# Weighing the decays of two head pairs by one VectorE instruction

**Profile.** The page is one execution under the profiler, slowest core; times in us unless marked ns, Lnnn a source line. Parts: engine busy times, 40 slices in busy tenths (PEclk is TensorE's granted clock), DMA queues, the critical chain, the costliest instruction groups (busy, mean ns, idle before and its releaser), DMA issues.

```text
span 1085.8 us, 47657 instructions
## 1 busy us (share of the span) xinstructions
PE 955.8 (88%) x20374; PEld 563.1 (52%) x20374; DVE 850.2 (78%) x1362; ACT 780.4 (72%) x1520; POOL 350.1 (32%) x391
## 2 busy tenths in 40 slices
PE   4899888899888988898899989998899989799995
PEld 2455545555454544554555545554555545458862
DVE  5689787888977887888889878987698877775464
ACT  3788787887778877878878788887789876433331
POOL 8611131131221401311313223113123123575375
PEclk9899999999999999999999999999999999899997
DMA  3403101100111101011001011011011002256631
GB/s 76 152 16 101 33 16 36 42 17 15 23 35 34 38 3 33 17 36 43 17 15 32 25 34 38 3 35 34 17 42 37 15 15 81 62 144 171 155 76 40
DMA packets 111754, 50.36 MB, mean 46 GB/s; under 512 B 85752, under 2 KB 104504, under 8 KB 111544
## 3 DMA queue, kind: packets, MB, share of 16 engines
q1 hardware_dynamic: 98072, 41.54, 14.8%
q0 software_dynamic: 3072, 3.15, 1.1%
q10 hardware_dynamic: 10400, 2.62, 1.1%
HBM read 24.66 MB, written 10.49 MB: 32 GB/s over the span
## 4 chain that ended last, share of the span: by engine, by line
PE 50%; issue 17%; ACT 14%; DVE 12%; POOL 4%; DMA 1%; SPq 0%; ACTq 0%; DVEq 0%; POOLq 0%
PE ybank L1121 9%; PE ring L1026 8%; PE ring L1101 4%; PE ring L1060 4%; ACT em L1493 3%; PE oss L1136 3%; PE ring L1046 3%; DVE em L1939 3%; PE ring L978 2%; PE ring L1037 2%; PE oss L1139 2%; POOL xs L656 2%; DVE yt L1946 2%; POOL zs L656 2%; ACT gs L1575 2%
## 5 line engine op out<-in xcount | busy, mean ns | idle before, releaser
L1939 DVE TENSOR_TENSOR em<-em,gs 128x1536 f32<-128x1536 f32 (+1 forms) x192 | 300.3, 1583 | 11.5 <-ACT em L1493 10.7
L1493 ACT ACTIVATE em<-ring 128x512 f32<-128x512 f32 x480 | 248.8, 598 | 25.2 <-PE ring L1101 20.9
L1121 PE MATMUL ybank<-em,xdt 64*32 64x64 f32 (+1 forms) x12288 | 180.1, 237 | 26.5 <-issue 25.3
L1121 PEld LDWEIGHTS ybank<-em,xdt 64*32 64x32 f32 x12288 | 150.5, 105 | 88.1 <-issue 60.4
L597 POOL TENSOR_TENSOR ysq<-yg 128x512 f32<-128x512 f32 x72 | 84.5, 1173 | 279.3 <-DVE yg L1959 279.3
L1101 PE MATMUL ring<-rt,lt 128*64 128x512 bf16 x960 | 145.6, 392 | 20.2 <-ACT em L1493 11.7
L1967 DVE TENSOR_TENSOR on<-oss,rr 128x256 f32<-128x256 f32 x96 | 40.4, 421 | 79.3 <-ACT rr L1510 74.4
L604 POOL TENSOR_TENSOR x_t<-on,x_b 128x256 f32<-128x256 f32 x48 | 41.7, 869 | 182.1 <-DVE on L1967 182.1
L1946 DVE SCALAR_TENSOR_TENSOR yt<-xs,col,ybank 128x256 f32<-128x256 f32 x192 | 83.1, 474 | 21.2 <-PE ybank L1121 21.1
L1101 PEld LDWEIGHTS ring<-rt,lt 128*64 128x64 bf16 x960 | 44.4, 109 | 105.3 <-issue 41.3
L604 POOL TENSOR_TENSOR x_b<-on,x_b 128x256 f32<-128x256 f32 x48 | 35.0, 730 | 194.4 <-DVE on L1967 194.4
(11 more groups left out here) (311 smaller groups left out, 1816.2 us busy)
## 6 DMA issues: line engine op xcount, KB each, us to landing
x_b<-x_t SPq DMA_DIRECT2D x48, 128.0 KB
rt<-wcat SPq DMA_DIRECT2D x64, 96.0 KB, 2.1
cm<-bc SPq DMA_DIRECT2D x24, 224.0 KB, 2.6
rt<-lt SPq DMA_DIRECT2D x120, 24.0 KB
sorted_y<-yt ACTq DMA_DIRECT2D x10, 256.0 KB
sorted_x<-h_b SPq DMA_DIRECT2D x4, 512.0 KB, 4.4
cw<-in_L_conv_t_cw SPq DMA_DIRECT2D x6, 320.0 KB
cw<-in_L_conv_b_cw SPq DMA_DIRECT2D x6, 320.0 KB, 3.3
```

What stands on the lines that cost most here:

```text
L1121: mm = pe.matmul(ybank[QUAD * q:QUAD * (q + 1), ab, to:to + hi - lo], xdt[m % 2][rows, 8 * (i % 2) + 4 * first + q, r, :], em[rows, p % EM ...
L1493: emptied(act.activation(em[:, p % EM_SLOTS, :, HALF * j:HALF * (j + 1)], o.rearrange("p (h t) -> p h t", h=HEADS), ACT.Exp), "seg", n, i, ...
L1939: dve.tensor_tensor(e, e, gs[n % 2][:, i:i + 1, 0:wide].to_broadcast([P, HEADS, wide]), ALU.mult).then_inc(s_w, 1)
```

**Old kernel.**

| | before |
|---|---|
| time, median of 3 runs | 1090.97 us (1089.29 to 1095.66) |
| span of the profiled execution | 1085.8 us |
| TensorE matmul busy | 955.8 us (88%) |
| VectorE busy | 850.2 us (78%) |
| ScalarE busy | 780.4 us (72%) |
| GpSimd busy | 350.1 us (32%) |
| weighings (L1939) | 192, 300.3 us, mean 1583 ns |
| mixes (L1121 MATMUL) | 12288, 180.1 us |
| chain that ended last | PE 50%, issue 17%, ACT 14%, DVE 12%, POOL 4% |

**Computes.**

```python
def mamba2(x, Win, conv_w, conv_b, dt_bias, A_log, D, gnorm, Wout):
    ...                                   # projection, causal convolution of 4 taps, silu
    dt = jax.nn.softplus(dt + dt_bias)
    dA = jnp.exp(dt * -jnp.exp(A_log))
    xdt = xh * dt[..., None]
    def step(h, inp):
        dA_t, xdt_t, B_t, C_t = inp
        h = dA_t[:, :, None, None] * h + xdt_t[..., None] * B_t[:, None, None, :]
        return (h, jnp.einsum('bhpn,bn->bhp', h, C_t))
    ...
    y = jnp.swapaxes(ys, 0, 1) + D[None, None, :, None] * xh
    y = y.reshape(b, l, DIN) * jax.nn.silu(z)
    return rmsnorm(y, gnorm) @ Wout

for i in range(6):                        # x has 2 batches, 128 times, 16 bands, 64 channels
    xt = xt + mamba2(rmsnorm(xt, t_norm[i]), ...)   # along time
    xb = xb + mamba2(rmsnorm(xb, b_norm[i]), ...)   # along bands
# and behind it a mixture of 16 experts, two per token
```

**Change tried.**

`weigh` takes a couple `j` instead of a pair `i`: it waits for the exponentials of both pairs, multiplies two neighbouring slots of `em` by one instruction and adds 2 to the semaphore. There is one call for a couple: for the first couple at the place of the first call, for the second at the place of its first call (ahead of `add_skip(k, 0)`), for the third at the place of its second call (behind `finish_dt(n)`), and for the fourth where its two calls already stood together. In the last block the calls are joined likewise, the third and fourth couples' at the place of their second call.

```diff
-            def weigh(n, i):
-                p = NPAIR * n + i
-                q, count = turn["seg", n, i, HH]
-                dve.wait_ge(s_read[q], count + 1)
-                dve.wait_ge(s_gram, 4 * n + i // 2 + 1)
+            def weigh(n, j):
+
+                p = NPAIR * n + 2 * j
+                for i in (2 * j, 2 * j + 1):
+                    q, count = turn["seg", n, i, HH]
+                    dve.wait_ge(s_read[q], count + 1)
+                dve.wait_ge(s_gram, 4 * n + j + 1)
                 wide = HALF * len(BLOCKS[kind(n)])
-                e = em[:, p % EM_SLOTS, :, 0:wide]
-                dve.tensor_tensor(e, e, gs[n % 2][:, i:i + 1, 0:wide].to_broadcast([P, HEADS, wide]),
-                                  ALU.mult).then_inc(s_w, 1)
+                e = em[:, p % EM_SLOTS:p % EM_SLOTS + 2, :, 0:wide]
+                dve.tensor_tensor(e, e, gs[n % 2][:, 2 * j:2 * j + 2, 0:wide].rearrange("p (u o) t -> p u o t", o=1)
+                                  .to_broadcast([P, 2, HEADS, wide]), ALU.mult).then_inc(s_w, 2)
...
                 weigh(k, 0)
                 if k == 0:
                     h_of(1, 0)
-                weigh(k, 1)
                 if k:
                     norm_out(k - 1, 3)
                 x_dt(k, 1)
-                weigh(k, 2)
+                weigh(k, 1)
                 add_skip(k, 0)
-                weigh(k, 3)
                 gate_y(k, 0)
                 if more:
                     h_of(n, 1)
                 x_dt(k, 2)
-                weigh(k, 4)
                 if more:
                     bias_dt(n)
                 add_skip(k, 1)
                 gate_y(k, 1)
                 if more:
                     finish_dt(n)
-                weigh(k, 5)
+                weigh(k, 2)
                 norm_out(k, 0)
...
                 norm_out(k, 1)
                 x_dt(k, 3)
-                weigh(k, 6)
-                weigh(k, 7)
+                weigh(k, 3)
```

More of the change, by code:

```diff
@@ L2165, in _ @@
             weigh(LAST, 0)
-            weigh(LAST, 1)
             norm_out(LAST - 1, 3)
             x_dt(LAST, 1)
-            weigh(LAST, 2)
+            weigh(LAST, 1)
             add_skip(LAST, 0)
-            weigh(LAST, 3)
             gate_y(LAST, 0)
             x_dt(LAST, 2)
-            weigh(LAST, 4)
             add_skip(LAST, 1)
             gate_y(LAST, 1)
-            weigh(LAST, 5)
+            weigh(LAST, 2)
             x_dt(LAST, 3)
             norm_out(LAST, 0)
-            weigh(LAST, 6)
             add_skip(LAST, 2)
             gate_y(LAST, 2)
-            weigh(LAST, 7)
+            weigh(LAST, 3)
             norm_out(LAST, 1)
```

**Estimate beforehand.** The chain was taken to run by turns through TensorE (88% busy) and the weighings. 12 x 4.5 + 11 x 3.6 + about 2 for the last block = 96 us, less 13, gave 1174 us, range 1135 to 1202.

**Outcome.** The edit cost 15.2% of the run time.

The changed kernel took 1259.05 us (median of 4 runs, 1254.95 to 1261.27) beside 1090.56 us before: ratio 1.1519, 95% interval 1.1482 to 1.1555. It is slower by 168 us, much more than the 83 us that were forecast, and outside the range.

A forecast was written before the change was run, and what follows sets the result against it.

The forecast's parts named there:

- the wait: Third couple: the joined weighing ends later, so its first mix starts 4.0 us later (time block), 3.2 us (bands block).
- 0.9 us of it comes back: Third couple, time block: second mix ends near 516.3 instead of 513.21, 3.1 us later, though the first starts 4.0 later.
- the first couple: First couple: the joined weighing waits for exponentials ending at 534.04; 1.4 us per time block, 0.4 estimated per bands block.
- the 13 us taken off: TensorE's waits without a visible cause may partly fall into the new waits, so 13 us come off the sum.
- the saving: Joined weighings save some 0.15 us fixed cost 96 times, 14 us of VectorE, which is not the bound.

**Why the prediction was wrong in size.**

The direction and the place were right, the size was half of what was measured: 1174 us forecast, 1259 measured, range 1135 to 1202.

**The main cause.** The third couple's weighings stood on either side of the next block's dt steps. The first ran while VectorE would have waited for TensorE anyway, and released the first mix ahead of the second weighing. Joined at the later place, both run behind the dt steps, and the mix that needs only the first slot waits for the end of an instruction over two (3.35 us in a time block). TensorE stood there for 3.9 us, where its matmuls had hardly waited before (0.9 us for weighings in the whole execution, now 117.6), with the next block's cumulative sum and projections behind the mix in its queue. With this couple alone joined, the kernel before went from 1093.47 to 1211.98 us. With this couple's joined weighing alone moved up, the changed kernel went from 1259 to 1160 us. So this one place holds some 60 to 70% of the 168 us.

**Step by step.**

- *Right: the wait.* It was forecast that the third couple's first mix starts 4.0 us later in a time block and 3.2 us in a bands block. Measured, the stretch ahead of it grew by 4.2 and 2.9 us.
- *Wrong: that 0.9 us of it comes back.* The forecast let the second mix of a time block end only 3.1 us later, though the first starts 4.0 us later. The 0.9 us are nearly all one standstill of 0.79 us inside the old second mix, which the rows show in one time block and for which the profile names no releaser; the sum let it vanish. On average it was hardly there. In the kernel before, the stretch from the first to the end of the second mix took 3.75 us in a time block, and it took 3.59 us where the wait was filled and the clock was full: 0.16 us to be had, not 0.9. Ten of the twelve time blocks took 3.51 to 3.68 us; the one that was read took 4.73, and one other 4.49.
- *Missing: TensorE's clock.* This is the largest term that failed: nothing in the sum stood for it. Instead of shrinking, the stretch behind the wait grew from 3.75 to 5.41 us in a time block and from 3.50 to 4.31 us in a bands block, at a granted clock of 0.65 in the block that was looked at, where a block of the kernel before had 1.00. The raw projection's four matmuls took 2.08 us there in place of 1.13, and on the mean of all blocks one of them took 1.03 to 1.07 us in place of 0.64. With constants multiplied in the wait, so that TensorE did not stand, the clock stayed at 1.00, the projection took 1.13 us, and the kernel took 1217 us in place of 1259, though the third couple's mix started as late as without them. So the clock behind this wait alone was worth about 42 us, a quarter of the loss; 34 us of it lie in this stretch itself. The Trainium skill says of this, in "TensorE: Matmul & The Clock Gate", section "What's actually happening", that the array's clock passes a gate which a monitor of the array's activity sets, with half the rate as the idle state; the trace agrees, with full rate in the filled wait's stretch and 0.65 on average behind the empty wait.
- *Too small: the first couple.* It was forecast that the first couple's joined weighing starts, and its mix with it, 1.4 us later in a time and 0.4 us later in a bands block; the way to a block's first mix grew by 1.7 and 2.0 us, 40 us in all in place of 21. The 0.4 us had no working beside it. The trace of the kernel before has a bands block in which the first mix starts at 571.67 us, while the second weighing (571.03 us, 1.21 us long) still runs: it was released by the first weighing alone, and now waits for a joined one of 2.29 us. The two mixes behind this wait then took 1.58 us in place of 2.27 in a bands block and 2.09 in place of 1.84 in a time block, so that the couple cost about 36 us.
- *Wrong: the 13 us taken off* for waits of TensorE without a visible cause, which were to vanish into the new ones. The mixes' waits of that kind were 25.3 us before and 22.6 us after, and on the chain they were 17% of 1085.8 us before and 16% of 1255.3 us after.
- *Right: the saving is real and off the path.* VectorE's weighings fell by 19.3 us (300.3 to 281.0; 14 were estimated), on the mean 0.2 us for each of the 96 joins, and the kernel was no faster for it.

The forecast fell short by 85 us. The clock (42), the first couple (36 - 21 = 15), the 13 us taken off and the 0.9 us of the twelve time blocks (12 x 0.74 = 9) come to 79 of them; the terms touch each other, so this sum is an estimate.

The Trainium skill's page "VectorE: DVE Perf Modes", section "The TRN2 errata", holds that a large tile pays the fixed latency once and small ones each time; the trace agrees with one instruction of 3.35 us in place of two that took 3.43 us in a row. What decided here was who waits for the end of the larger one.

**What was ruled out.** Joining as such is not the main cause: with all four couples joined but the third one early, 99 of the 168 us are gone. The place alone is not all of it either: with the third couple's weighings both late but as two instructions the kernel took 1156.73 us, 63 us above before, while the joined one took 1211.98. The late start and the common end have about equal shares of that couple's loss, the lower clock included in both.

**What is open.** The losses of the couples do not add up. With the third couple early, the two instructions for the first couple gave 21 us, and 49 us stayed. Of these some 23 us lie between the first couple's mixes and the second's, where the mixes now wait for `add_skip`, which stands behind the second couple's joined weighing (28.3 us in 31 waits); whether moving it ahead would free them was not tried. The last block has 8 us of them, and the rest was not taken apart.

**What to carry to other kernels.**

Before joining two instructions, ask who waits for the first of them alone, and what ran between them: the join moves the first one's end to the second one's, and what it saves (0.2 us here, on the mean) is small beside a wait of 3.9 us. If the engine that waits is TensorE, price the stretch behind the wait at the lower clock too: here that was about 42 of the 168 us. And read a stretch's slack from the mean over all its repetitions, as one time block showed 0.9 us where the twelve had 0.16 on average.

**What the runs showed of the hardware that was not expected.**

With the long waits for the weighing in place, the granted clock was lower in the stretches behind them: its mean over the execution went from 0.984 to 0.933, and TensorE's busy time for the same matmuls from 955.8 to 1007.6 us. Useless matmuls in those waits brought the clock back to 0.969 and made the kernel 42 us faster than without them. With the third couple's weighings late but separate, two time blocks had the same wait of 2.32 us. One kept its speed (1.13 us for the raw projection, granted clock 1.00 from the first mix to the end of the second), and the other did not (granted clock 0.65):

```profile
589.24 1.56 PE L1121 MATMUL ybank<-em,xdt 64*32 64x128 f32 x64 [2.32 <-DVE em L1939]
590.72 0.79 PE L1005 MATMUL ring<-dta,tri_bands 128*128 128x128 f32 x2
591.45 1.75 PE L1037 MATMUL ring<-h_b,win 64*128 64x512 f32 x4
```

So a wait of the same length went with a lower clock behind it in one block and not in the other. In that kernel five of the twelve time blocks kept their speed (3.51 or 3.68 us from the first mix to the end of the second) and seven did not (4.94 to 5.88 us); in the changed kernel, whose waits are longer, none did (4.94 us or more). What decides it in a block is not shown.
